# Moving jobs in a hand-written slot schedule: a projection, a root and its multiply, and the routing steps

## The chip, the cores and the metric

The kernel runs on one core of a Trainium2 chip. The metric is the device time of one launch in microseconds, here the median of three runs.

## The reference

Four layers run one after another over x of shape (16, 256, 128), float32, each followed by a residual sum and a layer norm:

```python
x = _layernorm(x + _L0_attn_ref(x, ...))   # RWKV-like scan over the batch, then an MLP
x = _layernorm(x + _L0_ffn_ref(x, ...))    # 8 experts, 2 for each token
x = _layernorm(x + _L1_attn_ref(x, ...))   # 16 heads of 8, q and k normalised
x = _layernorm(x + _L1_ffn_ref(x, ...))    # attention with 4 expert projections, 2 for each token
```

What the change touches belongs to the last two. In the third layer q and k are divided by the root of their mean square:

```python
qkv = jnp.einsum('bnc,cd->bnd', x, W_qkv) + b_qkv
q = _rmsnorm(q, qn_w)
k = _rmsnorm(k, kn_w)
attn = jax.nn.softmax(jnp.einsum('bhqd,bhkd->bhqk', q, k) * scale, axis=-1)
```

In the fourth each token picks two of four experts by a softmax of its logits, and each expert has its own q, k and v:

```python
logits = x @ router_w + router_b
probs = jax.nn.softmax(logits, axis=-1)
_, top2 = jax.lax.top_k(probs, 2)
v = (xg @ wv[e] + bv[e]).reshape(b, s, h, hd)
att = jnp.where(validg[:, None, None, :], att, -1000000000.0)
```

## The kernel before, in words

The program has three parts that overlap: layer 0's mixer (`layer0`), its experts (`experts`), and everything of layer 1 (`attention`). Each engine runs through one common list, `program_order`, and issues from it what is its own, so the order on each engine is written out by hand and the engines meet only at semaphores.

The attention part is a software pipeline. A **period** r is worked through in 24 **slots**, numbered i; in period r the scores and exponentials of the last layer belong to batch r, and everything ahead of them in the chain to a later batch: `b = r + 1` for the projections of q, k and v and for the route, `b = r + 2` for the end of the third layer, `b = r + 3` to `r + 5` for its scores and its q, k, v. Periods run from -6 to 17; up to -2 they are interleaved with the experts, from -1 on they run alone, with some sums of layer 0 between them at first. The letter E in names stands for the last layer, L for the third.

In each slot TensorE (`attention_tensor`) issues the scores of the next slot (`scores`) and, woven into them, the products whose row maxima are needed one period ahead (`max_scores`), then `weigh` (probabilities times values), then its `jobs`. The products for the maxima alternate between two PSUM banks: bank 4 for the first of a slot, bank 5 for the second, and TensorE may write a bank again only when DVE has reduced what was in it. Bank 6 (`x0`) and bank 7 (`x1`) are shared by all jobs and by `weigh` in the same manner (`take(bank, ...)` waits for the engine that last had to read it).

DVE's slot (`attention_vector`) has a fixed form, which decides what stands ahead of what:

```python
maximum(r, i, 0)
evacuations(r, i)
maximum(r, i, 1)
follow_ups(r, i)
```

`maximum` is one TENSOR_REDUCE of a 128x512 bank (L1493). `evacuations` takes PSUM results away (q at L1549, o_e at L1597, qkv at L1562, x_sum at L1583, lg at L1587); `follow_ups` does small work on SBUF.

The jobs that the change moves are these.

- **project_v** (TensorE) multiplies x5T by wv for half t of the rows, into bank 7: half 0 in slot 3, half 1 in slot 15 of period r for batch r + 1. ScalarE copies it to v_e (`evacuate_v`, L1361) in slots 4 and 16. `weigh` of batch r + 1 first needs it in slot 12 of the next period.
- **The root** of q's and k's mean squares: DVE makes a first guess by integer arithmetic (L1565 to L1567, three TENSOR_SCALAR on 128x64) in slot 15, POOL refines it in three rounds of four operations (`root_steps`, L1243 to L1246) in slot 17, and DVE multiplies q and k by it (L1624, a TENSOR_TENSOR of 128x512 in SBUF) in slot 20. POOL and ScalarE split the product into parts in slots 22 and 23 (L1308, L1312, L1344).
- **The route** of batch r + 1 on DVE: `softmax_of_logits` in slot 0, `compare` in slot 1, `members` in slot 2, `rank_of_members` in slot 3, `route_of_members` in slot 4. TensorE transposes it in slot 5 (L1799), ScalarE copies it to routeT (L1424) in slot 6.

Neighbours of these: POOL's queue has on_l (L1322) in slot 16, q_high (L1220) in slots 11, 14, 17 and 22, on_e (L1289) in slots 10, 13, 17 and 21, the layer norm's root (L1209 to L1212) in slot 19, k_high (`round_k`, L1231) in slots 12, 15, 20 and 0, and x_all (L1294) in slot 21. k_high is the float16 part of the k that ScalarE evacuates (L1352) in slots 11, 15, 20 and 0; TensorE's maxima of a group g need it, for the last group from slot 2 on. SP issues the DMAs of the attention (`attention_sync`), which the change does not touch.

## Time and profile before

| | us |
|---|---|
| median of three runs (lowest 1351.04, highest 1359.51) | 1356.8 |
| the profiled execution | 1351.04 |
| its span, first to last instruction | 1349.2 |
| a period of the attention part from 577 us on | 55.0 |

The profiled execution is the fastest of the three; durations are taken from it. The span holds about 560 us in which layer 0, the experts and the first attention periods overlap, then the attention periods alone. Times inside the trace are counted from the start of the span. One period, from 852 to 908 us, is read below together with the beginning of the next; the steady ones are alike to a few hundredths of a microsecond. Consecutive records of one engine overlap by up to 0.1 us, as a record includes the end of its write.

### The profile page before, as it was taken

To read this page: it belongs to the slowest core of one execution; us is meant where nothing else is said; L and a number is where in the kernel's file an instruction comes from. 1 tells how busy PE (TensorE), PEld (TensorE's weight loads), DVE (VectorE), ACT (ScalarE), POOL (GpSimd) and SP (SyncE) were. 2 spreads that over 40 slices of the span, in tenths; PEclk is the share of its full clock that TensorE was granted. 3 is DMA by queue.
4 is the path that set the end of the run, shared out by engine and by line. 5 is a ranking of instruction groups with operands and counts; after the bars stand their busy time and mean duration, and the time that the engine had idled before them with its cause. 6 is when DMAs were issued, how large, how long until landed. Compare 5 with 4: busy or idle time off the path is not lost.

```text
span 1349.2 us, 30595 instructions
## 1 busy us (share of the span) xinstructions
PE 1144.8 (85%) x11664; PEld 697.4 (52%) x11664; DVE 943.1 (70%) x2280; ACT 728.1 (54%) x1244; POOL 662.7 (49%) x1054
## 2 busy tenths in 40 slices
PE   4878788677756778999999999999999999999885
PEld 2545567565423334555555555555555555555544
DVE  4788653255338888788788787887878878757544
ACT  3654243233442446666666666676667666663641
POOL 2467534472256744645556456464564553534430
PEclk7998799897657688999999999999999999999988
DMA  9910347663011100110210101101011020110110
GB/s 342 379 34 30 120 140 229 184 197 104 9 27 31 29 14 3 43 36 14 48 33 18 40 11 47 35 15 41 10 47 36 15 48 22 29 42 10 37 39 9
DMA packets 69481, 87.53 MB, mean 65 GB/s; under 512 B 22062, under 2 KB 54104, under 8 KB 65880
## 3 DMA queue, kind: packets, MB, share of 16 engines
q1 hardware_dynamic: 65240, 77.18, 19.7%
q0 software_dynamic: 4096, 8.40, 2.1%
q8 instruction: 94, 1.54, 0.5%
q14 instruction: 51, 0.42, 0.1%
HBM read 52.16 MB, written 32.21 MB: 63 GB/s over the span
## 4 chain that ended last, share of the span: by engine, by line
PE 52%; DVE 22%; ACT 9%; issue 6%; POOL 5%; SPq 3%; DMA 2%; ACTq 0%; DVEq 0%; POOLq 0%
PE ps L1681 26%; PE ps L1761 11%; DVE mneg_e L1493 5%; PE ps L864 5%; PE ps L1784 3%; DVE mneg_l L1493 3%; POOL gathered L568 2%; PE ps L960 2%; ACT probs L1336 2%; DVE q L1549 2%; ACT k L1352 2%; PE ps L1781 1%; DVE x_all L847 1%; PE ps L1899 1%; PE ps L1829 1%
## 5 line engine op out<-in xcount | busy, mean ns | idle before, releaser
L1336 ACT ACTIVATE probs<-ps 128x1024 f32<-128x1024 f32 x384 | 389.2, 1023 | 194.1 <-PE ps L1681 193.3
L1493 DVE TENSOR_REDUCE mneg_e<-ps 128x2 f32<-128x512 f32 x512 | 339.3, 685 | 49.3 <-PE ps L1681 45.0
L1493 DVE TENSOR_REDUCE mneg_l<-ps 128x2 f32<-128x512 f32 x256 | 167.8, 682 | 47.2 <-PE ps L1681 45.7
L1681 PE MATMUL ps<-k_high,q_high 32*128 32x256 f16 x1024 | 151.9, 279 | 36.5 <-DVE mneg_e L1493 23.9
L1681 PE MATMUL ps<-q_high,k_high 32*128 32x256 f16 x1024 | 140.5, 275 | 4.1 <-ACT probs L1336 2.8
L1761 PE MATMUL ps<-probs,v_e 128*32 128x256 f32 x2048 | 138.5, 389 | 3.3 <-DVE o_e L1597 2.6
L1681 PE MATMUL ps<-q_low,k_high 32*128 32x256 f16 x1024 | 139.3, 272 | 0.0
L1681 PE MATMUL ps<-q_high,k_low 32*128 32x256 f16 x1024 | 138.9, 271 | 0.0
L1549 DVE SCALAR_TENSOR_TENSOR q<-ps,bq,pick 128x256 f32<-128x256 f32 x128 | 56.0, 479 | 68.1 <-PE ps L1681 68.0
L1231 POOL CAST k_high<-k 128x512 f16<-128x512 f32 x64 | 39.2, 612 | 125.1 <-ACT k L1352 125.1
L1289 POOL TENSOR_TENSOR on_e<-o_e,on_e 128x512 f32<-128x512 f32 x60 | 76.1, 1271 | 45.1 <-DMA on_e<-scratch_e 45.1
L1681 PE MATMUL ps<-kT,qT 32*128 32x256 f16 x512 | 75.8, 283 | 22.6 <-DVE mneg_l L1493 20.8
L1681 PEld LDWEIGHTS ps<-q_high,k_high 32*128 32x128 f16 x1024 | 48.6, 92 | 82.2 <-issue 59.7
L551 POOL DMA_INDIRECT by_expert<-x_all,places x64 | 63.8, 997 | 51.7 <-DVE places L805 35.4
L1681 PEld LDWEIGHTS ps<-k_high,q_high 32*128 32x128 f16 x1024 | 53.4, 93 | 67.8 <-DVE mneg_e L1493 44.3
L1276 POOL CAST routeT<-routeT 21x256 f16<-21x256 f32 x16 | 6.2, 387 | 157.3 <-ACT routeT L1424 157.3
L1761 PEld LDWEIGHTS ps<-probs,v_e 128*32 128x32 f32 x2048 | 53.9, 110 | 53.8 <-issue 20.8
L568 POOL DMA_INDIRECT gathered<-by_expert,places x64 | 61.9, 967 | 39.2 <-DMA by_expert<-y_tokens 22.1
L1681 PE MATMUL ps<-x5T,wq 128*128 128x256 f32 x256 | 74.7, 416 | 4.7 <-ACT k L1352 3.9
L1761 PE MATMUL ps<-probs,v_l 128*32 128x256 f32 x1024 | 73.9, 410 | 1.2 <-DVE qkv L1562 0.3
L1225 POOL TENSOR_TENSOR q_low<-q,q_high 128x512 f16<-128x512 f32 x64 | 73.8, 1153 | 0.0
L1236 POOL TENSOR_TENSOR k_low<-k,k_high 128x512 f16<-128x512 f32 x64 | 73.8, 1153 | 0.0
(245 smaller groups left out, 2453.0 us busy)
## 6 DMA issues: line engine op xcount, KB each, us to landing
by_expert<-expert_w SPq DMA_DIRECT2D x12, 1536.0 KB, 14.4
expert_w<-in_expert_w SPq DMA_DIRECT2D x48, 321.0 KB, 3.8
on_e<-scratch_e SPq DMA_DIRECT2D x60, 256.0 KB, 4.7
tokens<-by_expert SPq DMA_DIRECT2D x48, 128.0 KB, 2.7
by_expert<-y_tokens SPq DMA_DIRECT2D x48, 128.0 KB
on_l<-scratch_l SPq DMA_DIRECT2D x128, 32.0 KB, 1.8
sums_l<-o_l SPq DMA_DIRECT2D x128, 2.0 KB
q_high<-shiftT_e SPq DMA_DIRECT2D x128, 2.0 KB
```

Of the source, the lines that this page charges most:

```text
L551: pool.indirect_dma_start(by_expert[g], bass.IndirectOffsetOnAxis(ap=places[:, n, at:at + 1], axis=0), x_all[:, at, :], None).then_inc(z.s ...
L568: pool.indirect_dma_start(gathered[:, k % 2, n, t, :], None, by_expert[g], bass.IndirectOffsetOnAxis(ap=places[:, n, k * CT + t:k * CT + t ...
L864: return pe.matmul(o, l, r, start=start, stop=stop)
L1225: pool.tensor_tensor(q_low[:, b % 2, g], q32[:, g % 2], q_high[:, b % 2, g], ALU.subtract)\
L1236: pool.tensor_tensor(k_low[:, b % 2, g], k32[:, g % 2], k_high[:, b % 2, g], ALU.subtract)\
L1289: pool.tensor_tensor(on_e[:, :, g], o_e[:, :, g], on_e[:, :, g], ALU.mult).then_inc(E.on_ready, 1)
L1336: act.activation(probs[:, probs_slot(r, i)].rearrange("p j s -> p (j s)"), s_banks(i).rearrange("p j s -> p (j s)"), ACT.Exp, scale=0.5 if ...
L1493: v.tensor_reduce(to, tiles(max_bank(k)), axis=AX, op=ALU.max, negate=True).then_inc(kind.max_used, 1)
L1549: last = v.scalar_tensor_tensor(q32[:, g % 2, c, :], x0[:, c * S:(c + 1) * S], bq[:, c, g:g + 1], pick[:, c, :], ALU.add, ALU.mult)
L1681: return pe.matmul(o, l, r, start=start, stop=stop)
L1761: last = pe.matmul(x1[ROW * j:ROW * (j + 1), to * S:(to + 1) * S], values, probs[:, probs_slot(r, first + 2 * t + j // 2), j % 2, c * S:(c ...
L1784: last = pe.matmul(x0[:, c * S:(c + 1) * S], wk[:, c, g, :], x5T[:, b % 2], start=False, stop=True, skip_group_check=True)
```

## The change

Eight pieces of work go to other slots, with their waits and operands unchanged. project_v of half 1 goes from TensorE's slot 15 to slot 23, behind project_k, and its copy on ScalarE from slot 16 to slot 0 of the next period, ahead of the copy of k. The guess goes from DVE's slot 15, where it stood between the two maxima, to slot 17, behind both; the root steps on POOL from slot 17 to 18, which puts them behind on_e; the multiply from slot 20 to 21. members, rank and route each go one slot later.

```diff
@@ -1268,7 +1268,7 @@
                         rest_of_q(r + 1, (13, 16).index(i))
                     if i in (14, 16):
                         rest_of_k(r + 1, (14, 16).index(i))
-                    if i == 17 and valid(r + 5):
+                    if i == 18 and valid(r + 5):
                         root_steps(r + 5)
                     b = r + 1
                     if i == 6 and valid(b):
@@ -1384,8 +1384,8 @@
 
                     if i == 4:
                         evacuate_v(r + 1, 0)
-                    if i == 16:
-                        evacuate_v(r + 1, 1)
+                    if i == 0:
+                        evacuate_v(r, 1)
                     b = r + 6
                     if i == 20 and valid(b):
                         act.wait_ge(s.x4T_ps, b + 1)
@@ -1561,11 +1561,6 @@
                             v.wait_ge(s.k_split_ready, b)
                         v.tensor_tensor(qkv[:, :, t, :], x1[:, 0:3 * D].rearrange("p (c d) -> p c d", c=3),
                                         bqkv[:].rearrange("p (c d) -> p c d", c=3), ALU.add).then_inc(s.qkv_ready, 1)
-                    if i == 15 and valid(b):
-                        link(v.tensor_scalar(ms[:], ms[:], 1.0 / HD, RMS_EPS, ALU.mult, ALU.add))
-                        link(v.tensor_scalar(rqk[:].bitcast(I32), ms[:].bitcast(I32), 1, None, ALU.arith_shift_right))
-                        v.tensor_scalar(rqk[:].bitcast(I32), rqk[:].bitcast(I32), -1.0, float(ROOT_GUESS),
-                                        ALU.mult, ALU.add).then_inc(s.guess_ready, 1)
                     b = r - 2
                     if i in (3, 7) and valid(b):
                         t = i // 4
@@ -1619,7 +1614,12 @@
                         sums_of_squares(b, 0)
                     if i == 14 and valid(b):
                         sums_of_squares(b, 1)
-                    if i == 20 and valid(b):
+                    if i == 17 and valid(b):
+                        link(v.tensor_scalar(ms[:], ms[:], 1.0 / HD, RMS_EPS, ALU.mult, ALU.add))
+                        link(v.tensor_scalar(rqk[:].bitcast(I32), ms[:].bitcast(I32), 1, None, ALU.arith_shift_right))
+                        v.tensor_scalar(rqk[:].bitcast(I32), rqk[:].bitcast(I32), -1.0, float(ROOT_GUESS),
+                                        ALU.mult, ALU.add).then_inc(s.guess_ready, 1)
+                    if i == 21 and valid(b):
                         v.wait_ge(s.rqk_ready, b + 1)
                         v.tensor_tensor(qk, qk, rqk[:].unsqueeze(2).broadcast_to([P, 2 * T * H, HD]), ALU.mult)\
                             .then_inc(s.qn_ready, 1)
@@ -1641,11 +1641,11 @@
                         softmax_of_logits(r + 1)
                     if i == 1 and valid(r + 1):
                         compare()
-                    if i == 2 and valid(r + 1):
+                    if i == 3 and valid(r + 1):
                         members()
-                    if i == 3 and valid(r + 1):
+                    if i == 4 and valid(r + 1):
                         rank_of_members(r + 1)
-                    if i == 4 and valid(r + 1):
+                    if i == 5 and valid(r + 1):
                         route_of_members(r + 1)
 
                 def slot(r, i):
@@ -1817,7 +1817,7 @@
                         project_k(b, 3)
                     if i == 3:
                         project_v(b, 0)
-                    if i == 15:
+                    if i == 23:
                         project_v(b, 1)
                     b = r
                     if i in (3, 8) and valid(b):
```

Line numbers in the changed kernel are five lower behind the removed lines, up to the guess; the guess is at L1618 to L1620 there, o_e at L1592.

DVE's queue of a steady period, from the guess to the logits, in the kernel before (L1493 is a maximum, L1549 q, L1583 x_sum, L1497 and L1500 the layer norm's sums, L1624 the multiply):

```order
L1565 TENSOR_SCALAR ms<-ms 128x64
L1566 TENSOR_SCALAR rqk<-ms 128x64
L1567 TENSOR_SCALAR rqk<-rqk 128x64
L1493 TENSOR_REDUCE mneg_e<-ps 128x2 x2
L1549 SCALAR_TENSOR_TENSOR q<-ps,bq,pick 128x256 x2
L1493 TENSOR_REDUCE mneg_e<-ps 128x2 x4
L1597 TENSOR_TENSOR o_e<-ps,weight 128x2x256
...
L1493 TENSOR_REDUCE mneg_e<-ps 128x2 x2
L1624 TENSOR_TENSOR qkv<-qkv,rqk 128x512
L1493 TENSOR_REDUCE mneg_e<-ps 128x2
L1549 SCALAR_TENSOR_TENSOR q<-ps,bq,pick 128x256 x2
L1493 TENSOR_REDUCE mneg_e<-ps 128x2 x2
```

The same stretch in the changed kernel:

```order
L1493 TENSOR_REDUCE mneg_e<-ps 128x2 x3
L1618 TENSOR_SCALAR ms<-ms 128x64
L1619 TENSOR_SCALAR rqk<-ms 128x64
L1620 TENSOR_SCALAR rqk<-rqk 128x64
L1493 TENSOR_REDUCE mneg_e<-ps 128x2
L1592 TENSOR_TENSOR o_e<-ps,weight 128x2x256
...
L1493 TENSOR_REDUCE mneg_e<-ps 128x2 x3
L1549 SCALAR_TENSOR_TENSOR q<-ps,bq,pick 128x256 x2
L1493 TENSOR_REDUCE mneg_e<-ps 128x2
L1624 TENSOR_TENSOR qkv<-qkv,rqk 128x512
L1493 TENSOR_REDUCE mneg_e<-ps 128x2
```

The guess now stands between the two maxima ahead of o_e, and the multiply behind q, between the second maximum of slot 21 and the first of slot 22.

TensorE's queue at the end of slot 23 and the start of slot 0 in the changed kernel (L1784 is project_k, the rows behind wv are the scores and maxima that TensorE issues in slot 0); before, the row of wv stood in slot 15 behind `ps<-x5T,wq`:

```order
L1781 MATMUL ps<-routeT,sel_mask 128x256 x2
L1784 MATMUL ps<-x5T,wk 128x256 x2
L1681 MATMUL ps<-wv,x5T 128x512
L1681 MATMUL ps<-qT,kT 128x256 x2
L1681 MATMUL ps<-k_high,q_high 128x256 x2
```

ScalarE's queue behind it in the changed kernel (L1336 are exponentials, the first of them slot 0's):

```order
L1403 ACTIVATE pr<-lg 128x8
L1344 CAST k_split<-qkv 128x64x8
L1336 ACTIVATE probs<-ps 128x1024
L1361 COPY v_e<-ps 128x16x32
L1352 ACTIVATE k<-ps,bk 128x256 x2
```

The copy of v is ahead of the copy of k, whose rounding on POOL TensorE's maxima of slot 2 wait for.

## Rows read from the trace of the kernel before

**Rows 1.** Page, busy time and share of the span of each engine.

```profile
PE 1144.8 (85%) x11664; PEld 697.4 (52%) x11664; DVE 943.1 (70%) x2280; ACT 728.1 (54%) x1244; POOL 662.7 (49%) x1054
```

**Rows 2.** Windows, one period: length, busy us of each engine, PEclk, DMA share, GB/s.

```profile
852.00:907.00 55.00, 52.35 (x648) 30.50 (x647) 44.33 (x101) 36.99 (x55) 29.41 (x48) 1.00 0.13 30
```

**Rows 3.** Timeline of TensorE, slots 23 to 1: start, us, operation, idle before it.

```profile
906.17 0.39 PE L1681 MATMUL ps<-k_high,q_high 32*128 32x256 f16 x2 [0.21 <-DVE mneg_e L1493]
...
910.22 0.37 PE L1681 MATMUL ps<-k_high,q_high 32*128 32x256 f16 x2 [0.80 <-POOL k_high L1231]
```

**Rows 4.** Timeline of DVE, slots 15 to 22.

```profile
887.39 0.18 DVE L1565 TENSOR_SCALAR ms<-ms 128x64 f32<-128x64 f32 x1
...
893.01 1.29 DVE L1493 TENSOR_REDUCE mneg_e<-ps 128x2 f32<-128x512 f32 x2 [0.79 <-PE ps L1681]
...
895.33 1.29 DVE L1493 TENSOR_REDUCE mneg_e<-ps 128x2 f32<-128x512 f32 x2 [0.17 <-PE ps L1681]
...
900.37 0.68 DVE L1624 TENSOR_TENSOR qkv<-qkv,rqk 128x512 f32<-128x512 f32 x1
...
902.24 0.88 DVE L1549 SCALAR_TENSOR_TENSOR q<-ps,bq,pick 128x256 f32<-128x256 f32 x2 [0.59 <-PE ps L1681]
```

**Rows 5.** Timeline of TensorE, slots 15 and 16.

```profile
889.54 1.02 PE L1681 MATMUL ps<-wv,x5T 128*128 128x512 f32 x2
890.50 0.28 PE L1681 MATMUL ps<-q_high,k_high 32*128 32x256 f16 x2
```

**Rows 6.** Timeline of POOL, slots 16 to 21.

```profile
892.35 1.26 POOL L1322 TENSOR_TENSOR on_l<-o_l,on_l 128x512 f32<-128x512 f32 x1 [0.92 <-DMA on_l<-scratch_l]
893.57 0.60 POOL L1220 CAST q_high<-q 128x512 f16<-128x512 f32 x1
...
903.05 0.73 POOL L1294 TENSOR_TENSOR x_all<-x_all,bproj 128x256 f32<-128x256 f32 x1
```

**Rows 7.** Page, costliest groups: busy us, mean ns, idle before.

```profile
L1289 POOL TENSOR_TENSOR on_e<-o_e,on_e 128x512 f32<-128x512 f32 x60 | 76.1, 1271 | 45.1 <-DMA on_e<-scratch_e 45.1
```

**Rows 8.** DVE at two earlier places, and line L833: ns min/median/max.

```profile
345.69 1.20 DVE L1624 TENSOR_TENSOR qkv<-qkv,rqk 128x512 f32<-128x512 f32 x1 [4.53 <-POOL rqk L1246]
...
433.85 2.61 DVE L833 TENSOR_SCALAR x_all<-x_all,mv_sum,rstd_sum 128x128 f32<-128x128 f32 x4
...
L833 DVE TENSOR_SCALAR x_all<-x_all,mv_sum,rstd_sum x32: 330/340/1310, 272.0 to 508.8; 128x128 f32<-128x128 f32 x32
```

**Rows 9.** Timeline of POOL at these two places.

```profile
345.61 0.72 POOL L1294 TENSOR_TENSOR x_all<-x_all,bproj 128x256 f32<-128x256 f32 x1
...
434.32 1.25 POOL L1322 TENSOR_TENSOR on_l<-o_l,on_l 128x512 f32<-128x512 f32 x1
```

**Rows 10.** Timeline of ScalarE, slot 23.

```profile
907.08 0.21 ACT L1403 ACTIVATE pr<-lg 128x8 f32<-128x8 f32 x1 [0.90 <-DVE lg L1638]
```

**Rows 11.** Line L1361, the copy of v: ns min/median/max.

```profile
L1361 ACT COPY v_e<-ps x32: 585/585/586, 400.2 to 1265.6; 128x512 f32<-128x512 f32 x32
```

**Rows 12.** Timeline of DVE, slots 2 to 5.

```profile
856.14 0.69 DVE L1493 TENSOR_REDUCE mneg_e<-ps 128x2 f32<-128x512 f32 x1
...
857.94 0.18 DVE L1523 TENSOR_TENSOR above<-above,equal 128x32 f32<-128x32 f32 x1
...
860.40 0.18 DVE L1528 TENSOR_TENSOR equal<-member,tri 128x32 f32<-128x32 f32 x1
...
860.84 1.48 DVE L1493 TENSOR_REDUCE mneg_e<-ps 128x2 f32<-128x512 f32 x2
862.23 0.16 DVE L1534 TENSOR_SCALAR route<-member 128x8 f32<-128x8 f32 x1
...
864.20 0.69 DVE L1493 TENSOR_REDUCE mneg_e<-ps 128x2 f32<-128x512 f32 x1 [0.72 <-PE ps L1681]
```

**Rows 13.** Timeline of TensorE, slot 5.

```profile
865.18 0.40 PE L1799 MATMUL ps<-ident,route 128*21 128x128 f32 x2
```

**Rows 14.** Timeline of ScalarE, slot 6.

```profile
865.77 0.36 ACT L1424 COPY routeT<-ps 21x256 f32<-21x256 f32 x1
```


## The prediction

> **What bounds the kernel now.** I read the page first, then the windows of single periods, then TensorE's timeline of one period for its gaps, and only then the queues that feed each gap. The page has TensorE busy 85% of the span and no other engine over 70% [rows 1]. The windows show where that comes from: from 577 us on, each pass through the 24 slots (a period) takes 55.0 us, and in it TensorE is busy 52.35 us at a granted clock of 1.00 (2.4 GHz) [rows 2]. So TensorE bounds the attention part, and only 2.65 us of a period are gaps. A change that keeps the work and moves it can win no more than these gaps, and loses whatever it adds to them. The largest gap is the same in each period: 0.80 us in slot 1, where a MATMUL of the maxima waits for POOL's rounding of the last k block; another is 0.21 us in slot 23, behind a maximum of DVE [rows 3]. Ahead of that one DVE has no idle time: from q at 902.24 its operations of slots 21 to 23 (q, two maxima, o_e, two maxima) follow one another until the maximum whose end lets TensorE go at 906.17 [rows 3, 4]. That is a second bound, at that place alone.
>
> I follow one period and count how far TensorE is ahead of (minus) or behind (plus) the time at which it did the same thing before.
>
> **project_v out of slot 15.** Its two records start at 889.54 and the next scores at 890.50, where the end of wq at about 889.65 would have allowed them: 0.85 us [rows 5]. Nothing else held TensorE there, so it runs 0.85 ahead. Taking the guess out of DVE's slot 15 gives nothing: TensorE did not wait for DVE there.
>
> **The guess in slot 17.** Three TENSOR_SCALAR, 0.18 us for the first, 0.64 in all with the gaps of their links, before which and after which DVE runs maxima [rows 4]. In slot 15 POOL was idle beside them. In slot 17 DVE gets to them behind the first of the two maxima of 893.01, at 893.01 + 0.60 - 0.85 = 892.76. There POOL is inside on_l (892.35 to 893.61), which waits for a DMA issued from slot 13 and does not move with slot 15; q_high (to 894.17) and, as the change puts it ahead of the root steps, on_e of 1.27 us follow back to back [rows 6, 7]. What happens to such an operation is in the trace: the four TENSOR_SCALAR of L833 take 0.34 us each as a rule, but 2.61 us together where POOL runs on_l and its neighbours; the multiply L1624 took 1.20 us against POOL's x_all and takes 0.68 in a steady period, beside tiny operations of POOL [rows 4, 8, 9]. The record of 1.20 us goes on for 0.56 us after the x_all of POOL has ended: the operation stood still until then. Bounds: with no meeting the guess costs DVE 0.64 us, inside its slack of slots 17 and 18, and TensorE nothing. If all three wait in turn (to 893.61, 894.17 and 895.40) the guess ends at 895.5 and the maximum behind it at 896.15; TensorE writes into that bank for the second maximum of 895.33, at about 894.45 once it is 0.85 ahead, and loses 1.7 us. I take the middle, that only the first waits, as it is the one that is f32 like L833: guess done at 894.15, the maximum at 894.8, TensorE held 0.35. It is then 0.5 ahead.
>
> The Trainium skill, "SBUF — State Buffer", section "SBUF: two separate sides", has this as an exclusive lock of a port pair that VectorE and GpSimd share: a VectorE operation in a two-port mode, or with two inputs in SBUF, and a GpSimd operation shut one another out for a whole instruction. The rows above agree with it (1.20 against 0.68 us). By that rule it would take only a two-port mode in the integer operations for all three to wait; that is the first rival below.
>
> The root steps change place with on_e on POOL, so what stands behind the two in its queue starts as before; rqk comes 1.27 us later and its reader some 2.8 us later, so there is no new wait.
>
> **The multiply from slot 20 to 21.** In slot 20 it was free: DVE then idled 0.59 us ahead of its q of 902.24, waiting for TensorE [rows 4]. In slot 21 it stands in the run without idle time, so its 0.60 us (0.68 less the overlap of records) delay every maximum of slots 22 to 0. And it gets there at about 903.2, when POOL begins x_all (903.05 to 903.78) [rows 6]: the same pair as in the 1.20 us record. I add 0.5 (1.20 less 0.68); the bounds are 0 and 0.9. DVE's run then starts 0.5 early and is 1.1 longer: TensorE's gap of slot 23 ends at 906.17 - 0.5 + 1.1 = 906.8. It is 0.6 behind. That lg comes late from DVE delays ScalarE as well, which stood idle 0.90 us for it already [rows 10].
>
> **project_v in slot 23.** The same 0.85 us comes back: 1.45 behind. ScalarE now copies v ahead of k in slot 0. That copy is 0.585 us [rows 11], so k and POOL's k_high come that much later, and weigh of slot 0 waits some 0.5 us for the bank of v; both fall into the 0.80 us that TensorE lost there before. But the gap can't be had back. DVE's run from the first maximum of slot 0 to the one of 856.14 is without idle time too, and the bank of that maximum, free at 856.83, was already just in time for TensorE's maximum of slot 2 [rows 12]. DVE starts this run when TensorE gives it the first maximum, so it is late by the whole 1.45, less some 0.05. TensorE is 1.4 behind in slot 2; the gap of 0.80 has only changed its name to DVE.
>
> **Members, rank and route one slot later.** In slot 2 TensorE waits for nothing that stands behind members (857.94 to 858.55); nothing is won. Slot 3 now holds 0.62 us of members instead of the 0.40 of rank (from 860.40) ahead of the maximum of 860.84, for whose bank TensorE waits (two maxima take 1.48 us there instead of 1.28, as the second is handed over late): +0.2. Route (0.65 from 862.23) moves behind the maximum of 864.20, so it ends at 865.45, where the transposes that need it started at 865.18: 0.3 late. Behind them stands the ScalarE copy of routeT, which before was held by ScalarE itself until 865.77, so that only some 0.2 of it stays [rows 12 to 14]. If ScalarE covers nothing it is 0.3, if it absorbs all, 0. POOL is idle in these slots, so nothing is blocked here. TensorE is 1.8 behind: the loss of a whole period.
>
> **Sum.** The guess and the multiply exist in periods -1 to 10: 12 crossings from slot 15 to slot 2. 12 x 1.4 = 16.8. In the four later ones neither exists, TensorE keeps the 0.85 until project_v takes it back, and the loss to slot 2 is about 0. Members and route: 16 x 0.4 = 6.4. Together 23.2 us. The profiled execution took 1351.04 us (span 1349.2), so it would be 1374.2; it was the fastest of three, and the median shown is 1356.8, so I predict 1356.8 + 23.2 = 1380.0 us. In the part that runs beside the experts only the order around the root steps moves, where DVE waits out POOL's whole root chain in either order: 0. The first two crossings, which have other DVE work between, I charge like the rest.
>
> **Rivals.**
> - All three operations of the guess wait for POOL. Then TensorE is 1.7 - 0.85 = 0.85 behind in slot 18, the multiply adds 0.6 and about 0.15 of waiting, project_v 0.85: 2.4 in slot 2, 2.8 a period. 12 x 2.4 + 6.4 = 35 us, 1392. For it: L833's four were slow together. Against: two of the three work on integers, and no row shows those against a large POOL operation.
> - The blocking does not happen, as POOL falls otherwise than in the old trace. Then 0.85 ahead, DVE's run +0.6 (0.25 ahead), project_v +0.85: 0.6 in slot 2, 1.0 a period. 12 x 0.6 + 6.4 = 13.6 us, 1370. Against: POOL's records between the first and the last of [rows 6] leave no gap over 0.1 us, so wherever the two land they meet something of it.
> - DVE's run in slots 21 to 23 catches up inside the 0.85 of project_v, and only members and route are left: 6.4 us, 1363. Against: TensorE needs the maxima of that run before it gets to project_v.
> - The other side: project_v sinks into the gap of 0.80 in slot 1. The place is the wait for k_high; the gain is 0.80 x 16 = 12.8 us, 1344. It decides if TensorE can do without the bank of the maximum of 856.14 until 0.8 us after it is free now, that is, if DVE's run from slot 0 has 0.8 us to spare. That this gap is the largest of all speaks for it; that the maximum of 856.14 starts with no idle time ahead of it, 0.9 us after TensorE was let go, speaks against.
>
> **How the numbers follow.** Forecast (23 us) 0.42, all three wait 0.27, no blocking 0.14, only members and route 0.10, the gap is filled 0.07. A measurement of this kernel tells about 1% from no change, 13.6 us. The forecast and the first rival are slower by more; the second stands on the line, and I split it; the third is within. That gives slower 0.76, same 0.17, faster 0.07. The range leaves out the gain and the far end of the first rival: 1362 to 1396.
>
> **What would show it.** In the changed profile a steady period should be 56.8 us instead of 55.0 (57.8 by the first rival, 56.0 by the second). The first operation of the guess (L1618) should take about 0.9 us instead of 0.18, the multiply 1.1 to 1.2. TensorE's gap in slot 1 behind k_high should be near 0, with a gap behind a DVE maximum in slot 2 in its place; the gap ahead of the last maximum of slot 23 should be over 0.5; and a new wait of 0.3 before the transposes of route (L1799) should stand in slot 5. If the multiply stays at 0.68 and L1618 at 0.18, the blocking part is wrong. If the period is 55 or less, the reading that DVE's run in slots 0 to 2 is the bound behind the gap is wrong.

## The result and the profile after

| | before | changed |
|---|---|---|
| median of five runs, us | 1358.69 (1351.04 to 1359.51) | 1393.66 (1387.42 to 1398.56) |
| the profiled execution's span, us | 1349.2 | 1388.2 |
| mean of nine steady periods, from one exponential of the logits (L1403) to the next, us | 55.06 | 57.81 |

The changed kernel is slower: ratio 1.0248, 95% interval 1.0208 to 1.0288, which is +35.0 us on the medians. The spans differ by 39.0 us. Of these 24.8 lie in nine steady periods (577 to 1073 us before, 583 to 1103 us after); 6.0 in the start and the first crossings; 2.3 in the periods after the nine; and 5.9 in the last part, behind the last logits.

The page of the changed kernel has TensorE at a smaller share, though it does the same 11664 products:

```profile
PE 1170.3 (84%) x11664; PEld 704.6 (51%) x11664; DVE 954.4 (69%) x2280; ACT 734.3 (53%) x1244; POOL 661.6 (48%) x1054
```

Against [rows 1] TensorE is busy 25.5 us longer in the same products. The windows of the changed kernel, one for each of five steady periods (columns as in [rows 2]), show in what way:

```profile
697.48:755.93 58.45, 54.71 (x650) 31.45 (x649) 45.54 (x100) 37.66 (x56) 29.63 (x48) 0.98 0.13 29
755.93:812.78 56.85, 53.09 (x648) 30.33 (x647) 45.54 (x100) 37.59 (x55) 29.59 (x48) 1.00 0.14 29
812.78:871.97 59.19, 54.73 (x648) 31.01 (x647) 46.24 (x100) 37.66 (x56) 29.59 (x48) 0.97 0.13 28
871.97:929.43 57.46, 53.09 (x647) 30.21 (x646) 46.15 (x100) 37.47 (x55) 29.59 (x48) 0.99 0.13 29
929.43:987.84 58.41, 54.90 (x649) 31.31 (x649) 45.47 (x100) 37.25 (x55) 29.97 (x48) 0.98 0.14 29
```

Before, a steady period is 55.0 us at a granted clock of 1.00. Here three of the nine take about 57 us at 1.00, two take 57.5 us at 0.99 (the longest wait behind the guess, and the first 0.8 to 0.9 us of a slow stretch at their end), and four take 58.4 to 59.2 us at 0.97 or 0.98. So two things have to be told apart, what the moved work costs and what TensorE's clock costs.

**The clock.** Windows of 1 us, first over slots 22 to 0 of one period and then over the same slots of the period before it, show a stretch at 0.50 (1.2 GHz) and one without:

```profile
925.50:926.50 1.00, 0.73 (x12) 0.31 (x10) 1.00 (x2) 0.83 (x3) 0.37 (x2) 1.00 0.00 0
926.50:927.50 1.00, 0.78 (x10) 0.57 (x10) 1.00 (x3) 0.52 (x2) 1.00 (x2) 1.00 0.00 0
927.50:928.50 1.00, 0.76 (x8) 0.27 (x7) 1.00 (x4) 0.71 (x1) 0.00 (x1) 1.00 0.00 0
928.50:929.50 1.00, 0.98 (x5) 0.59 (x6) 0.97 (x5) 0.07 (x1) 0.00 (x0) 0.57 0.00 0
929.50:930.50 1.00, 1.00 (x4) 0.82 (x3) 0.50 (x1) 1.00 (x3) 0.00 (x0) 0.50 0.00 0
930.50:931.50 1.00, 1.00 (x3) 0.73 (x3) 0.00 (x0) 0.57 (x1) 0.00 (x0) 0.50 0.00 0
931.50:932.50 1.00, 1.00 (x2) 0.00 (x0) 0.00 (x0) 0.00 (x0) 0.00 (x0) 0.72 0.00 0
```

```profile
868.50:869.50 1.00, 0.50 (x13) 0.12 (x6) 1.00 (x3) 0.74 (x2) 0.82 (x2) 1.00 0.00 0
869.50:870.50 1.00, 0.95 (x15) 0.67 (x10) 1.00 (x3) 0.78 (x1) 0.54 (x1) 1.00 0.00 0
870.50:871.50 1.00, 0.79 (x8) 0.29 (x9) 1.00 (x3) 0.25 (x1) 0.00 (x0) 1.00 0.00 0
871.50:872.50 1.00, 1.00 (x7) 0.90 (x6) 0.96 (x4) 0.54 (x2) 0.00 (x0) 1.00 0.00 0
```

In both, TensorE had short gaps before it; in one the clock then fell to 1.2 GHz and came back at 932.1, in the other it stayed at 2.4 GHz. What TensorE does in the slow stretch is a run of float32 products, and these take up to 1.9 times as long. Timeline of TensorE, slots 22 to 1 of the period that slows down:

```profile
926.72 0.28 PE L1681 MATMUL ps<-k_high,q_high 32*128 32x256 f16 x1 [0.50 <-DVE mneg_e L1493]
...
928.52 0.51 PE L1681 MATMUL ps<-k_high,q_high 32*128 32x256 f16 x2 [0.21 <-DVE mneg_e L1493]
...
929.36 1.91 PE L1784 MATMUL ps<-x5T,wk 128*128 128x256 f32 x4
931.07 1.52 PE L1681 MATMUL ps<-wv,x5T 128*128 128x512 f32 x2
...
933.26 1.07 PE L1761 MATMUL ps<-probs,v_e 128*32 128x256 f32 x16 [0.33 <-ACT v_e L1361]
...
934.99 0.37 PE L1681 MATMUL ps<-k_high,q_high 32*128 32x256 f16 x2 [0.33 <-DVE mneg_e L1493]
```

One period earlier the same products of wk and wv take 1.03 and 1.02 us:

```profile
871.60 1.03 PE L1784 MATMUL ps<-x5T,wk 128*128 128x256 f32 x4
872.47 1.02 PE L1681 MATMUL ps<-wv,x5T 128*128 128x512 f32 x2
```

The Trainium skill, "TensorE: Matmul & The Clock Gate", section "Part 1: The HAM clock gate", says that the slow clock is the default and that activity releases it. By that rule a kernel that spaces TensorE's work can lose clock as well as time, and the trace agrees: the kernel before has no such stretch in its steady periods, while in the changed one five begin (at 696.5, 812.6, 928.7, 1044.7 and 1102.7 us, the first four at the end of every second period), and each costs 1.2 to 1.55 us.

**The moved work.** The guess and its neighbours on DVE, then POOL beside them:

```profile
913.26 0.69 DVE L1493 TENSOR_REDUCE mneg_e<-ps 128x2 f32<-128x512 f32 x1 [0.34 <-PE ps L1681]
913.86 0.79 DVE L1618 TENSOR_SCALAR ms<-ms 128x64 f32<-128x64 f32 x1
914.68 0.52 DVE L1619 TENSOR_SCALAR rqk<-ms 128x64 int32<-128x64 int32 x1
915.24 1.19 DVE L1620 TENSOR_SCALAR rqk<-rqk 128x64 int32<-128x64 int32 x1
916.35 0.68 DVE L1493 TENSOR_REDUCE mneg_e<-ps 128x2 f32<-128x512 f32 x1
...
924.98 1.08 DVE L1624 TENSOR_TENSOR qkv<-qkv,rqk 128x512 f32<-128x512 f32 x1
```

```profile
913.32 1.28 POOL L1322 TENSOR_TENSOR on_l<-o_l,on_l 128x512 f32<-128x512 f32 x1 [0.78 <-DMA on_l<-scratch_l]
914.54 0.61 POOL L1220 CAST q_high<-q 128x512 f16<-128x512 f32 x1
915.11 1.27 POOL L1289 TENSOR_TENSOR on_e<-o_e,on_e 128x512 f32<-128x512 f32 x1
...
924.23 0.73 POOL L1294 TENSOR_TENSOR x_all<-x_all,bproj 128x256 f32<-128x256 f32 x1
924.91 0.61 POOL L1220 CAST q_high<-q 128x512 f16<-128x512 f32 x1
```

Means of these operations over the nine periods, by group (0.18, 0.20 and 0.20 us before):

```profile
L1620 DVE TENSOR_SCALAR rqk<-rqk 128x64 int32<-128x64 int32 x9 | 9.1, 1009 | 0.3
L1619 DVE TENSOR_SCALAR rqk<-ms 128x64 int32<-128x64 int32 x9 | 6.0, 672 | 0.3
L1618 DVE TENSOR_SCALAR ms<-ms 128x64 f32<-128x64 f32 x9 | 3.6, 405 | 0.0
```

In the timeline the three operations of the guess end at 914.65, 915.20 and 916.43, each 0.05 us behind the end of an operation of POOL (914.60, 915.15, 916.38). The integer ones wait just as the float32 one does. The multiply stands still until POOL's q_high ends at 925.52 and takes 0.54 us from there, to 926.06; from 924.98 it would have ended at 925.66. TensorE waits behind the guess for the bank of a maximum, and one transpose waits for route:

```profile
886.47 0.38 PE L1799 MATMUL ps<-ident,route 128*21 128x128 f32 x2 [0.35 <-DVE route L1537]
...
917.08 0.28 PE L1681 MATMUL ps<-k_high,q_high 32*128 32x256 f16 x1 [1.35 <-DVE mneg_e L1493]
```

The table follows TensorE through the nine steady periods by four records of its timeline: the start of the last wq of slot 15 (counted from the first scores of slot 0), of wproj in slot 18, of project_k's wk in slot 23, and the next slot 0. Means in us, worked out from the starts:

| stretch | before | changed | more | forecast |
|---|---|---|---|---|
| slot 0 to slot 15 | 35.92 | 36.38 | +0.46 | +0.35 |
| slot 15 to slot 18 | 7.48 | 7.32 | -0.16 | -0.5 |
| slot 18 to slot 23 | 10.70 | 11.69 | +0.99 | +1.1 |
| slot 23 to slot 0 | 0.96 | 2.61 | +1.65 | +0.85 |
| a period so counted | 55.06 | 58.00 | +2.94 | +1.8 |

The last stretch is 1.82 us in four periods (+0.86, what was forecast) and 3.04 to 3.37 in the five in which the clock falls. Without the clock the last line would be +2.1. (So counted the nine periods are cut elsewhere than by L1403 and hold one slow stretch more, hence 58.00 beside 57.81.)

In two of the nine periods the first stretch holds 0.5 us more. There POOL's rounding of k falls onto a small operation of DVE's softmax. Timelines of DVE, POOL and TensorE, slots 0 and 1:

```profile
817.30 0.61 DVE L1515 TENSOR_TENSOR pr<-pr,st 128x8 f32<-128x8 f32 x1
```

```profile
817.28 0.61 POOL L1231 CAST k_high<-k 128x512 f16<-128x512 f32 x1 [6.43 <-ACT k L1352]
```

```profile
818.79 0.37 PE L1681 MATMUL ps<-k_high,q_high 32*128 32x256 f16 x2 [0.86 <-DVE mneg_e L1493]
```

It takes 0.17 us elsewhere, waits here for POOL, and the gap that TensorE had behind k_high [rows 3] is back under the name of DVE. Both periods follow one of the longest slow stretches (3.37 and 3.33 us in the last line of the table). The later copy of k alone doesn't bring this about: in v_alone below, where the same copy is moved and the clock doesn't fall, the operation keeps its 0.17 us in all nine periods, and in multiply_alone, where it isn't moved, it takes 0.56 to 0.69 us in four, each of which begins with a slow stretch. So the meeting comes with the fall of the clock.

### The profile page after: what moved, and what is told of

Read it like the earlier page. It is cut to its first block, busy times and chain, and to the rows that moved or that the text cites. A ratio compares the mean times of both kernels' runs of the same rounds, so it can differ in the third digit from the quotient of the medians.

```text
span 1388.2 us, 30595 instructions
## 1 busy us (share of the span) xinstructions
PE 1170.3 (84%) x11664; PEld 704.6 (51%) x11664; DVE 954.4 (69%) x2280; ACT 734.3 (53%) x1244; POOL 661.6 (48%) x1054
## 4 chain that ended last, share of the span: by engine, by line
PE 52%; DVE 28%; issue 5%; ACT 5%; POOL 4%; SPq 3%; DMA 2%; ACTq 0%; DVEq 0%; POOLq 0%
PE ps L1681 25%; PE ps L1761 10%; DVE mneg_e L1493 8%; PE ps L864 5%; PE ps L1784 4%; DVE mneg_l L1493 3%; POOL gathered L568 2%; DVE q L1549 2%; PE ps L960 2%; PE ps L1781 2%; DVE x_all L847 1%; DVE o_e L1592 1%; DVE v_l L1671 1%; DVE qkv L1562 1%; ACT k L1352 1%
## 5 line engine op out<-in xcount | busy, mean ns | idle before, releaser
L1336 ACT ACTIVATE probs<-ps 128x1024 f32<-128x1024 f32 x384 | 389.4, 1024 | 222.7 <-PE ps L1681 221.2
L1493 DVE TENSOR_REDUCE mneg_e<-ps 128x2 f32<-128x512 f32 x512 | 337.0, 683 | 64.2 <-PE ps L1681 59.9
L1681 PE MATMUL ps<-k_high,q_high 32*128 32x256 f16 x1024 | 165.2, 279 | 47.9 <-DVE mneg_e L1493 44.8
L1493 DVE TENSOR_REDUCE mneg_l<-ps 128x2 f32<-128x512 f32 x256 | 167.9, 682 | 46.2 <-PE ps L1681 44.6
L1549 DVE SCALAR_TENSOR_TENSOR q<-ps,bq,pick 128x256 f32<-128x256 f32 x128 | 56.0, 479 | 75.1 <-PE ps L1681 75.1
L1681 PE MATMUL ps<-kT,qT 32*128 32x256 f16 x512 | 78.7, 285 | 21.5 <-DVE mneg_l L1493 19.9
```

The lines of the kernel that those rows point to most:

```text
L1336: act.activation(probs[:, probs_slot(r, i)].rearrange("p j s -> p (j s)"), s_banks(i).rearrange("p j s -> p (j s)"), ACT.Exp, scale=0.5 if ...
L1493: v.tensor_reduce(to, tiles(max_bank(k)), axis=AX, op=ALU.max, negate=True).then_inc(kind.max_used, 1)
L1549: last = v.scalar_tensor_tensor(q32[:, g % 2, c, :], x0[:, c * S:(c + 1) * S], bq[:, c, g:g + 1], pick[:, c, :], ALU.add, ALU.mult)
L1681: return pe.matmul(o, l, r, start=start, stop=stop)
```

## Experiments

Twelve kernels ran. Periods are means over the same nine steady ones; "clock falls in 5" means that five of the nine, cut by L1403, have a granted clock below 0.99. The change has four by this count, as its fifth slow stretch begins 0.6 us before the last of the nine ends. Periods and clocks are those of one profiled execution of each kernel, so how often the clock falls in another execution isn't known; eleven executions of the changed kernel took 1380.8 to 1398.6 us, at mean granted clocks between 0.911 and 0.923. Where the interval of a ratio holds 1.000, as with the guess, project_v and the route alone, the time by itself shows no change, and the text goes by the period. Each diff is against the kernel before unless it says otherwise; the moved blocks are those of the change.

### The guess alone, and the guess with the root

```diff
-                    if i == 15 and valid(b):
+                    if i == 17 and valid(b):
                         link(v.tensor_scalar(ms[:], ms[:], 1.0 / HD, RMS_EPS, ALU.mult, ALU.add))
```

In guess_and_root the root steps go from slot 17 to 18 as well.

> Before, with only the guess moved to slot 17; the root steps stay in slot 17, ahead of on_e, and so wait for the guess. Blocking theory: q_high blocks the first operation for some 0.6 us, but then POOL stands waiting for the guess, so the other two run in 0.20 us each; TensorE loses 0 to 0.2 us a period (55.0 to 55.2), total 0 to +3 us. Rival (the move of the guess itself is what costs, wherever on_e stands): as much as with the root moved too.

Measured: ratio 1.0012 (0.9978 to 1.0046), period 55.20, within the 55.0 to 55.2 of the blocking theory. The first operation is held less than it said, though (0.18 to 0.31 us in eight of the nine periods).

> Before, with only the guess moved to slot 17 (behind both maxima) and the root steps to slot 18, behind on_e. Blocking theory (a DVE operation of SBUF alone stands still until POOL's running operation ends, and each in turn): the guess meets q_high and then on_e, takes about 2.0 us instead of 0.64, and TensorE gets a gap of about 1 us behind a DVE maximum in slot 17; steady period 56.0 instead of 55.0, total +10 to +13 us. Rival (only DVE's own 0.64 us count, no blocking): period 55.0, total within 2 us.

Measured: ratio 1.0023 (0.9986 to 1.0061), period 55.38, clock never below 1.00. The first operation of the guess takes 0.19 to 1.32 us, the second 0.2 to 1.2, the third mostly 0.2, and TensorE's gap in slot 17 is 0.28 to 1.28 in eight periods. The waiting is there and its price is a third of the +1.0 expected. One reason is a wait that was there before, in slot 18, for ScalarE's copy of kT (L1455). Timeline of TensorE in the kernel before:

```profile
896.06 1.16 PE L1681 MATMUL ps<-wproj,on_l 128*128 128x128 f32 x8 [0.34 <-ACT kT L1455]
```

That gap is gone here: while TensorE is held in slot 17, the copy goes on. So a hold of 0.3 us is free (0.28 us of gap go with a period of 55.06).

### The multiply alone

```diff
-                    if i == 20 and valid(b):
+                    if i == 21 and valid(b):
                         v.wait_ge(s.rqk_ready, b + 1)
```

> Before, with only the multiply moved from slot 20 to 21. Theory (DVE has no idle time in slots 21 to 23): +0.6 to +0.7 us a period (55.65), seen as TensorE's gap of slot 23 growing from 0.21 to about 0.85; 12 periods have it, total +8 us. Rival (the run catches up before TensorE needs it): 55.0, total 0.

Measured: ratio 1.0070 (1.0035 to 1.0106), period 56.51, the multiply 0.70 to 0.77 us in most periods. The windows split it (multiply_alone, two steady periods):

```profile
574.00:629.63 55.63, 52.82 (x647) 30.52 (x646) 44.40 (x100) 37.08 (x55) 29.93 (x48) 1.00 0.13 30
629.63:686.92 57.29, 54.35 (x648) 31.11 (x648) 44.82 (x100) 37.42 (x56) 29.59 (x48) 0.97 0.13 29
```

The clock falls in 5. The four others are 55.63, 55.64, 55.71 and 56.08: in the first three the 0.6 us that the run of DVE in slots 21 to 23 gets longer, as expected, though not where it was looked for: the gap of slot 23 stays at 0.21 us, and no single gap of TensorE holds the 0.6. The five are 56.65 to 57.58. So about half of the 1.45 us that the multiply costs alone comes with the clock.

### The multiply alone, with the softmax's product out of POOL's way

```diff
-                    link(v.tensor_tensor(pr[:], pr[:], st[:, 2, :].unsqueeze(2).broadcast_to([P, T, E1]), ALU.mult))
...
                     if i == 2 and valid(r + 1):
                         members()
+                        link(v.tensor_tensor(pr[:], pr[:], st[:, 2, :].unsqueeze(2).broadcast_to([P, T, E1]), ALU.mult))
```

> The kernel before with the multiply in slot 21 (multiply_alone: 56.51 us a period against 55.06; 55.63 in periods that were not hit) and, besides, the softmax's product pr x 1/sum (the TENSOR_TENSOR of 128x8 of L1515) moved from slot 0 to the end of slot 2, where POOL is idle; the comparison then works on the numbers not yet divided, which have the same order. Theory: part of what multiply_alone cost is that this small operation comes later and meets POOL's rounding of k_high, waits for it, and TensorE's maxima of slots 1 and 2 wait in turn (a gap of 0.80 to 0.88 at 3.2 us after the first scores instead of at 2.54). Then the product at its new place takes 0.17, the gap is back at about 2.5 in every period, and the steady period is 55.6 to 55.9, about 1360 us. Rival: that meeting is only a companion and the lateness comes from the run of slots 21 to 23 itself; then the period stays at 56.3 to 56.6 and the time at 1367 to 1369.

Measured: ratio 1.0052 (1.0011 to 1.0093), period 56.22; the product takes 0.17 in every period, and of the gap of 0.80 to 0.89 us 0.17 to 0.60 is left in the periods that begin slow. The period lies between the two forecasts, next to the rival's, and the median of 1367.8 us is in the rival's range, with the kernel before at 1361.0 on that chip. The clock falls in 4 of the nine periods (56.59 to 57.00), four at 1.00 are 55.53 to 55.70, and one at 0.99 is 56.08. Both theories had left the clock out. The meeting costs at most 0.3 us a period on average.

### project_v alone

```diff
-                    if i == 16:
-                        evacuate_v(r + 1, 1)
+                    if i == 0:
+                        evacuate_v(r, 1)
...
-                    if i == 15:
+                    if i == 23:
                         project_v(b, 1)
```

> Before, with only project_v of half 1 and its copy moved (slots 15 and 16 to 23 and 0). Theory (DVE's run in slots 0 to 2 is the bound behind the gap of 0.80 us): the gap behind k_high shrinks to under 0.2 but a gap behind a DVE maximum and one behind the copy of v take its place; period 55.0 to 55.3, total 0 to +5 us. Rival (project_v fills the gap): period 54.2, total -12 us.

Measured: ratio 1.0025 (0.9995 to 1.0056), period 55.44, clock 1.00 throughout. A period in which nothing else is met is 54.8 to 54.9, a gain of 0.1 to 0.2; the rival that the gap of 0.80 is filled wanted 54.2. The gap splits into 0.34 behind the copy of v and 0.32 behind a maximum, as in the change. The other periods lose up to 1.4, where TensorE's new phase lets the multiply meet on_e.

### Members, rank and route alone

```diff
-                    if i == 2 and valid(r + 1):
+                    if i == 3 and valid(r + 1):
                         members()
...
-                    if i == 4 and valid(r + 1):
+                    if i == 5 and valid(r + 1):
                         route_of_members(r + 1)
```

> Before, with only members, rank and route moved one slot later. Theory: +0.2 in slot 4 (members ahead of a maximum instead of rank) and +0.2 in slot 5 (route late for its transposes, half absorbed by ScalarE): period 55.4, total +6 us. Rival (DVE's idle time covers both): 55.0, total 0. A new gap before L1799 of 0.3 tells them apart.

Measured: ratio 1.0031 (0.9996 to 1.0067), period 55.49, nearly the same in every one, clock 1.00. The gaps stand where the forecast put them: 0.20 at 9.1 us in slot 4 and 0.35 ahead of the transposes (L1799).

### The change without one of its parts

all_but_guess is the changed kernel with the guess back in slot 15, all_but_multiply with the multiply back in slot 20, all_but_v with project_v's half 1 and its copy back in 15 and 16. The diff of all_but_multiply against the changed kernel:

```diff
-                    if i == 21 and valid(b):
+                    if i == 20 and valid(b):
                         v.wait_ge(s.rqk_ready, b + 1)
```

> The changed kernel with the guess back in slot 15, between the maxima, where POOL is idle. Blocking theory: the guess takes 0.2 us for each operation again and TensorE's gap of 0.7 to 1.35 us in slot 17 is gone; the steady period falls from 57.8 to 56.5 (total 15 us under the changed kernel). Rival (the moves add up only as their single runs do, +0.3 a period for guess and root together): 57.5, total 3 us under.

> The changed kernel with the multiply back in slot 20. Theory: its 0.6 us and the 0.4 of its wait for POOL leave DVE's run of slots 21 to 23; period 56.8 (total 10 to 12 us under the changed kernel). Rival (guess and root come so late that the multiply in slot 20 waits for rqk or meets on_e): 57.3 or more.

> The change without its project_v part (half 1 of v back in TensorE's slot 15, its copy back in slot 16); all the rest as in the change. Tells what the early start of 0.85 us and its return in slot 23 are worth once the other parts are there. Steady period of the change: 57.8 us, of before 55.06; v_alone cost 0.38. Theory A (the parts only add up): 57.8 less 0.38, so 57.4 us and about 1387 us. Theory B (TensorE is late in slot 23 in any case, and v's 0.85 us there comes on top in full, as the guess has eaten the lead): 57.0 us and about 1382. Theory C (with the lead gone, the guess no longer meets on_l but q_high and on_e, so that its wait grows less or shifts, and nothing is saved): 57.8 and about 1392. The first operation of the guess should be at 0.2 to 0.6 us and the gap of slot 17 below the 0.72 to 1.35 us of the change in A and B.

| | ratio to before | period | clock falls in | periods at 1.00 |
|---|---|---|---|---|
| the change | 1.0248 (1.0208 to 1.0288) | 57.81 | 4 | 56.85 to 57.01 |
| all_but_guess | 1.0191 (1.0144 to 1.0238) | 57.46 | 6 | 55.88 to 56.29 |
| all_but_multiply | 1.0117 (1.0059 to 1.0174) | 56.20 | none | 55.83 to 56.70 |
| all_but_v | 1.0185 (1.0103 to 1.0267) | 57.68 | 6 | 56.53, 56.66 |

Windows of all_but_guess and of all_but_multiply, two periods each:

```profile
580.41:636.38 55.97, 53.02 (x648) 30.47 (x647) 44.10 (x100) 37.07 (x55) 29.90 (x48) 1.00 0.13 30
636.38:694.55 58.17, 54.72 (x648) 30.94 (x647) 44.72 (x100) 37.12 (x56) 29.97 (x48) 0.97 0.13 29
```

```profile
582.99:639.26 56.27, 52.64 (x648) 30.37 (x647) 45.59 (x100) 37.40 (x56) 29.57 (x48) 1.00 0.13 30
639.26:695.72 56.46, 52.65 (x648) 30.39 (x647) 45.74 (x100) 37.39 (x56) 29.53 (x48) 1.00 0.13 30
```

The multiply is the largest part: without it the period is 1.6 us shorter, where 1.0 was expected, and about half of the 1.6 comes with the clock, which the theory had left out. The guess, which both the forecast and the first rival had as the uncertain term, gives back 0.35 only, next to the number of the rival of all_but_guess (57.5; measured 57.46), but not for its reason: the wait of the guess goes (0.18, 0.20 and 0.20 us, no gap in slot 17) and about 0.9 us is won where the clock stays, of the 1.3 that the blocking theory had, but the clock falls in two periods more, and such a period is on average 2.1 us longer than those at 1.00, against 1.7 in the change. For v theory C had the number (57.8; measured 57.68), but not for its reason alone: at clock 1.00 the periods are some 0.35 us shorter than the change's, as A had it, and again more of them lose clock. The first operation of the guess was 0.19 to 1.20 us there and not 0.2 to 0.6.

### Which operations of DVE stand still beside POOL

Before, with three chained operations on tiles of their own added in DVE's slot 6, where POOL forms q_low and k_low. They feed nothing.

```diff
                         v.reciprocal(inverse_e[:], sums_e[:]).then_inc(E.inverse_ready, 1)
+                        for n in range(3):
+                            link(v.tensor_scalar(idle_out[:], idle_in[:], 1.0 / HD, RMS_EPS, ALU.mult, ALU.add))
```

In extra_int the operation is the integer shift of the guess, in extra_reduce a TENSOR_REDUCE of the same 128x64.

> Before, with three chained TENSOR_SCALAR (f32, 128x64, on tiles of their own, no part of the result) added on DVE in slot 6 behind the reciprocal, where POOL runs q_low, k_low, q_low of 1.15 us back to back. Blocking theory: they take 0.6 to 1.2 us each, 2.5 to 3.2 together, and TensorE gets a gap in slots 7 to 8. Rival (a slow POOL operation does not hold DVE; the new place of the guess was slow for another reason): 0.2 us each.

> As extra_scalar, but with three chained TENSOR_REDUCE (one input in SBUF, 128x64 to 128x2) in the same place. Blocking theory, by kind of operation: a reduction is not held, 0.2 us each, and the period stays at 55.0. Rival (whatever DVE does in SBUF is held by POOL): 0.6 to 1.2 us each, like the TENSOR_SCALAR.

> As extra_scalar, but the three TENSOR_SCALAR shift int32. If integer operations are held as f32 ones are: 0.6 to 1.2 us each. If they are not, as the forecast took it: 0.2 us each and a period of 55.0.

Groups of that line over the nine periods, one row for each kernel:

```profile
L1615 DVE TENSOR_SCALAR idle_out<-idle_in 128x64 f32<-128x64 f32 x27 | 30.3, 1122 | 0.6
```

```profile
L1615 DVE TENSOR_REDUCE idle_out<-idle_in 128x2 f32<-128x64 f32 x27 | 5.4, 201 | 0.6
```

```profile
L1615 DVE TENSOR_SCALAR idle_out<-idle_in 128x64 int32<-128x64 int32 x27 | 30.3, 1122 | 0.6
```

The times were 1391.3, 1352.5 and 1399.0 us, with the kernel before at 1362.4, 1353.2 and 1353.2 on the same chip (one execution of each added kernel). TENSOR_REDUCE came as expected, with a period of 55.06. The two TENSOR_SCALAR are held, but not 0.6 to 1.2 us each: of the 3.4 us of the three, 2.97 are in the first, and TensorE stands 2.03 us behind them. Timelines of extra_int:

```profile
892.77 2.97 DVE L1615 TENSOR_SCALAR idle_out<-idle_in 128x64 int32<-128x64 int32 x1
```

```profile
892.31 1.15 POOL L1227 TENSOR_TENSOR q_low<-q,q_high 128x512 f16<-128x512 f32 x1
893.43 1.14 POOL L1238 TENSOR_TENSOR k_low<-k,k_high 128x512 f16<-128x512 f32 x1
894.54 1.14 POOL L1227 TENSOR_TENSOR q_low<-q,q_high 128x512 f16<-128x512 f32 x1
```

It ends at 895.74, when POOL's row of three has ended (895.68). The Trainium skill, "SBUF — State Buffer", section "Who interferes with whom", says of VectorE in a two-port mode and GpSimd: "Whoever issues first gets the shared pair for the whole instruction", and the other is blocked. The runs agree for TENSOR_SCALAR of either type, but the price isn't bounded by one instruction: here the one was held through three of the other's.

## Why the prediction was right in sign, and what it left out

**What bounds the kernel.** Right. TensorE does the same work in both, every part of the loss is a gap in it or a stretch of its clock, and the bound of DVE behind the gap of 0.80 is real: v_alone gained 0.1 to 0.2 in its best periods and not 0.8.

**project_v out of slot 15, and its return.** Right in size: +0.86 between slots 23 and 0 where the clock stays. It was right too that ScalarE's copy and k_high fall into the old gap and give nothing back.

**The guess.** The term of the sum that was mis-sized. The prediction took "the middle, that only the first waits, as it is the one that is f32 like L833". The first rival had all three wait. That happens in five of the nine periods, and in the four others two of them do: means of 0.41, 0.67 and 1.01 us over the nine periods, in place of 0.9, 0.2 and 0.2. extra_int shows the reason for the choice to be wrong: an integer operation was held 2.97 us. Yet the rival's price was too high: it held TensorE 1.7 us, while the stretch from slot 15 to 18 comes out at -0.16, that is a hold of 0.7 beside the forecast's 0.35. One cover was in the trace and in neither reckoning, the 0.34 us that TensorE waited in slot 18 for ScalarE's copy of kT.

**The multiply.** 1.08 us long in seven of the nine periods, for which 1.1 to 1.2 was forecast, and +0.99 from slot 18 to 23 against +1.1. The size is right, in part by luck: the multiply came later than reckoned, when x_all had just ended, and stood beside the next in POOL's queue, q_high. The gap "ahead of the last maximum of slot 23", which "should be over 0.5", stayed at 0.21; the 0.50 us are one slot earlier, in slot 22.

**Members, rank and route.** Right: +0.43 in route_alone, against 0.4, with both gaps where they were expected.

**The clock.** The step that failed by being absent. The prediction wrote that a change which keeps the work "loses whatever it adds to them", the gaps, and read the granted clock of 1.00 as a given. It isn't: in five of nine periods TensorE's float32 products of wk and wv in slot 23, behind the gaps of slots 22 and 23, run at 1.2 GHz, wholly or in part. That is 0.8 us of the 2.94, and the meeting in slot 0 that comes with it is 0.1 more. That the moved multiply brings it about is shown, by one profiled execution each: the clock falls in five of nine periods with the multiply alone and in none in the change without it. That the gaps are the link is argued, not shown.

**The total.** Forecast 56.8 a period and 1380; measured 57.8 and 1393.7, which are the numbers of the first rival (57.8 and 1392). That rival's mechanism is shown, but not its price: of the 1.1 us a period by which the forecast was short, 0.35 is the guess, 0.8 the clock, 0.1 the meeting in slot 0, less 0.1 for the multiply. The agreement of the rival's total is in part chance. Outside the steady periods the last part of the span (+5.9 us), for which nothing was forecast, wasn't tested; TensorE is busy 4.0 us longer there, at a granted clock of 0.89 against 0.90.

The runs leave open why the clock falls in one period and not in the next: the windows above show gaps of much the same size ahead of both outcomes, and the size of a single gap doesn't decide it. Ahead of the fall at 1102.7 us the only gap of TensorE over 0.15 us in slots 22 and 23 is the 0.21 us that the kernel before has too, while a gap of 1.42 us in v_alone, 4.0 us ahead of the product of wk, left the clock at 1.00:

```profile
962.76 0.27 PE L1681 MATMUL ps<-k_high,q_high 32*128 32x256 f16 x1 [1.42 <-DVE mneg_e L1493]
```

In every run whose steady periods lost clock, either the multiply stood in slot 21 or three held operations had been added to DVE; in the six others none did.

## What to carry to other kernels

When a change adds work ahead of a dense run of TensorE, price the delay twice, once as idle time and once with that run at the lower clock, and look at the granted clock of every period rather than at its mean. Before a small SBUF-to-SBUF TENSOR_SCALAR or TENSOR_TENSOR is moved on DVE, lay POOL's queue beside its new place: 0.2 us can become 3 us, in float32 and in int32 alike. And look for waits further on that will hide a new one, since here up to 0.34 us of it was covered.

## What the runs showed of the hardware

- A TENSOR_SCALAR of 128x64 on SBUF takes 0.20 us alone and up to 2.97 us beside POOL's large operations, in float32 and in int32 alike; a TENSOR_REDUCE of the same tile at the same place keeps its 0.20 us.
- The held operation ends 0.05 or 0.06 us behind the end of one of POOL's, sometimes the first, sometimes the third in a row.
- After gaps of TensorE of 0.50 and 0.21 us in slots 22 and 23 the granted clock fell to 1.2 GHz at 928.7 us, while after gaps of the same size one period earlier it stayed at 2.4 GHz, as it did behind a gap of 1.42 us in v_alone. Of nine steady periods of TensorE it fell in five; in the kernel before and in v_alone in none.
- The fall made the two float32 products behind it 0.5 to 0.9 us longer each (1.91 and 1.52 us in place of 1.03 and 1.02).
